# Experts with shares spread in 64-row tiles and matmuls in another order, and the state terms of a linear attention moved ahead

## The diff under test

- The state terms stand ahead of the spending of block 6, not of block 7.
- The exponential of the gap between the two top logits is a power with base e on GpSimd, in place of an activation on ScalarE; ScalarE loads its Gelu table right after the layer norm.
- Six ups instead of four come first, without the 8 filling matmuls (`keep_busy`); later ups run four ahead of where they were.
- The shares are turned by ordinary matmuls with the identity; chunk 0 goes to partitions 0 to 15 and chunk 1 to 64 to 79 of `share_T`, which GpSimd has zeroed. The spreading matmuls contract over 64 rows each, in two different row tiles, with ups in between.
- A down waits for the gating of the same bank (`m_gated`), not for the addition.
- For the last expert the addition on VectorE is left out: `hres` and the gated outputs are both turned by matmuls that add up in PSUM.
- Shares are written to DRAM, and the output is stored, in one piece per chunk.

```diff
+            pool.wait_ge(d_spent, NB)
+            nc.gpsimd.memset(share_T[:, :], 0.0).then_inc(share_T_ready, 1)
+            pool.wait_ge(euler_set, 1)
+            pool.wait_ge(gap_ready, 1)
+            nc.gpsimd.tensor_tensor(gap_e[:, :], euler[:, :], gap[:, :], ALU.pow).then_inc(gap_exped, 1)
...
-                if j == NB - 1:
+                if j == NB - 2:
                     state_terms(0)
                     state_terms(1)
                 spend(j)
...
             def down(v):
                 e = v // NCH
                 if v >= 2:
-                    pe.wait_ge(m_added, v - 1)
+                    pe.wait_ge(m_gated, v - 1)
...
-            for u in range(4):
-                up(u)
-            keep_busy(6, 8)
-            for u in range(4, 6):
-                up(u)
+            def spread_share(v):
+                c = v % NCH
+                if v >= NCH:
+                    pe.wait_ge(share_w_ready, v - NCH + 1)
+                rows = slice(c * D, (c + 1) * D)
+                mm(bank(6 + c), C("pick_first")[rows, v // NCH * P:(v // NCH + 1) * P], chunk(share_T, c)[rows, :]).then_inc(share_w_ps, 1)
+
+            ups(0, 1, 2, 3, 4, 5)
+            pe.wait_ge(gap_ready, 1)
             down(0)
-            for u in range(6, 8):
-                up(u)
+            ups(6, 7)
             down(1)
             pe.wait_ge(share_ready, 1)
             for j in range(NB):
-                last = nc.tensor.transpose(ps[0:HALVES * E, 6 + j // 4, (j % 4) * P:(j % 4 + 1) * P],
-                                           share[:, 2 * j:2 * j + 2, :].rearrange("p h e -> p (h e)"), C("ident"))
+                at = j // 4 * D
+                last = mm(ps[at:at + HALVES * E, 6 + j // 4, (j % 4) * P:(j % 4 + 1) * P],
+                          share[:, 2 * j:2 * j + 2, :].rearrange("p h e -> p (h e)"), C("ident"))
             last.then_inc(share_turned, 1)
-            pe.wait_ge(share_T_ready, NCH)
-            for v in range(SPREAD):
...
+            ups(8, 9)
+            pe.wait_ge(share_T_ready, 1 + NCH)
+            spread_share(0)
+            spread_share(1)
+            ups(10, 11)
+            spread_share(2)
+            spread_share(3)
+            def turn(c, t):
+
+                for j in range(4):
+                    last = mm(ps[:, c, j * P:(j + 1) * P], t[:, j * P:(j + 1) * P], C("ident"), t is not y_last[c] and j == 0, t is y_last[c],
+                              skip_group_check=True)
+                return last
+
             for v in range(2, E * NCH):
                 down(v)
-                for u in (2 * v + 4, 2 * v + 5):
-                    if u < len(units):
-                        up(u)
+                ups(2 * v + 8, 2 * v + 9)
+                if v >= (E - 1) * NCH:
+                    c = v % NCH
+                    pe.wait_ge(m_added, (E - 2) * NCH + c + 1)
+                    turn(c, chunk(hres, c))
             for c in range(NCH):
-                pe.wait_ge(m_added, (E - 1) * NCH + c + 1)
-                for j in range(4 * c, 4 * c + 4):
-                    last = nc.tensor.transpose(ps[:, c, (j % 4) * P:(j % 4 + 1) * P], hres[:, j * P:(j + 1) * P], C("ident"))
-                last.then_inc(final_turned, 1)
+                pe.wait_ge(m_gated, (E - 1) * NCH + c + 1)
+                turn(c, y_last[c]).then_inc(final_turned, 1)
...
-            act.wait_ge(gap_ready, 1)
-            A_(gap_e[:, :], gap[:, :], ACT.Exp).then_inc(gap_exped, 1)
+            nc.scalar.preload_act_table(ACT.Gelu)
...
                 if u == 7:
                     act.wait_ge(share_turned, 1)
+                    act.wait_ge(share_T_ready, 1)
                     A_(chunk(share_T, 0)[0:HALVES * E, :], bank(6)[0:HALVES * E, :], ACT.Copy).then_inc(share_T_ready, 1)
-                    for w in range(SPREAD):
+                if u in (9, 11):
+                    for w in (u - 9, u - 8):
                         act.wait_ge(share_w_ps, w + 1)
                         A_(share_w[w], bank(6 + w % NCH), ACT.Copy).then_inc(share_w_ready, 1)
...
-                order.did(STT(y_part[:, v % 2, :], bank(4 + v % 2), W("moe_b2")[:, e:e + 1], gate, ALU.add, ALU.mult))
-                order.wait()
                 if v >= 2:
                     dve.wait_ge(m_added, v - 1)
+                STT(y_part[:, v % 2, :], bank(4 + v % 2), W("moe_b2")[:, e:e + 1], gate, ALU.add, ALU.mult).then_inc(m_gated, 1)
+                if e == E - 1:
+                    continue
+                dve.wait_ge(m_gated, v + 1)
                 TT(chunk(hres, c), chunk(hres, c), y_part[:, v % 2, :], ALU.add).then_inc(m_added, 1)
...
+            for c in range(NCH):
+                sp.wait_ge(final_tok, c + 1)
+                for half in range(HALVES):
+                    at = half * COLS + c * CH
+                    sp.dma_start(out[0, at:at + CH, :].rearrange("(j p) d -> p j d", p=P),
+                                 out_tok[:, 4 * c:4 * c + 4, half * D:(half + 1) * D]).then_inc(stored, 16)
```

More of the change, by code:

```diff
@@ L8 @@
+import math
 from contextlib import ExitStack
@@ L241, in build @@
         gap = sb("gap", [P, NT])
+        euler = sb("euler", [P, NT])
         gap_e = sb("gap_e", [P, NT])
@@ L253, in build @@
         y_part = view(3, CH)
+        y_last = [y_part[:, c, :] for c in range(NCH)]
         share_wide = [chunk(wide[:, k * COLS:(k + 1) * COLS], c) for k in range(E - SPREAD // NCH) for c in range(NCH)]
@@ L360, in build @@
         m_added = sem("m_added")
+        m_gated = sem("m_gated")
+        euler_set = sem("euler_set")
         final_turned = sem("final_turned")
@@ L495, in _ @@
                 sp.dma_start(lb[:, :], layer_b[i]).then_inc(layer_b_in, 16)
-            sp.wait_ge(share_T_ready, NCH)
-            sp.dma_start(share_dram.rearrange("h e t -> (h e) t"), share_T[0:HALVES * E, :]).then_inc(share_row_out, 16)
-            sp.wait_ge(share_row_out, 16)
+            sp.wait_ge(share_T_ready, 1 + NCH)
+            for c in range(NCH):
+                sp.dma_start(share_dram.rearrange("h e t -> (h e) t")[:, c * CH:(c + 1) * CH],
+                             chunk(share_T, c)[c * D:c * D + HALVES * E, :]).then_inc(share_row_out, 16)
+            sp.wait_ge(share_row_out, 16 * NCH)
             for k in range(E - SPREAD // NCH):
@@ L502, in _ @@
                                  share_dram[half, k + SPREAD // NCH, :].partition_broadcast(D)).then_inc(share_in[k], 16)
[L503 to L507, removed]
+            for c in range(NCH):
+                sp.wait_ge(final_tok, c + 1)
[3 more added lines that the diff above has]
+                                 out_tok[:, 4 * c:4 * c + 4, half * D:(half + 1) * D]).then_inc(stored, 16)
+            sp.wait_ge(stored, 16 * HALVES * NCH)
         @block.gpsimd
@@ L532, in _ @@
                     nc.gpsimd.tensor_tensor(f_rstd_sb[:, g, :], f_sumsq[:, g, :], minus_half[:, :], ALU.pow).then_inc(f_rstd, 1)
+            nc.gpsimd.memset(euler[:, :], math.e).then_inc(euler_set, 1)
             for b in range(4):
@@ L930, in down, with ups @@
                 last.then_inc(m_down, 1)
-            for u in range(4):
-                up(u)
-            keep_busy(6, 8)
-            for u in range(4, 6):
-                up(u)
+            def ups(*which):
+                for u in which:
+                    if u < len(units):
+                        up(u)
+            def spread_share(v):
[6 more added lines that the diff above has]
+            pe.wait_ge(gap_ready, 1)
             down(0)
-            for u in range(6, 8):
-                up(u)
+            ups(6, 7)
             down(1)
@@ L1504, in _ @@
             dve.wait_ge(share_turned, 1)
-            V.tensor_copy(chunk(share_T, 1)[0:HALVES * E, :], bank(7)[0:HALVES * E, :]).then_inc(share_T_ready, 1)
+            dve.wait_ge(share_T_ready, 1)
+            V.tensor_copy(chunk(share_T, 1)[D:D + HALVES * E, :], bank(7)[D:D + HALVES * E, :]).then_inc(share_T_ready, 1)
             for v in range(E * NCH):
@@ L1568, in make_consts @@
     c["vocab"] = np.stack([p, p + P, f], 1)
-    c["pick_first"] = np.concatenate([p[:, None] == p[None, :] // D * E + e for e in range(SPREAD // NCH)], 1)
+    c["pick_first"] = np.concatenate([p[:, None] % D == p[None, :] // D * E + e for e in range(SPREAD // NCH)], 1)
     c["iota_e"] = np.broadcast_to(np.arange(E)[None, :], (P, E))
```

## The computation

```python
# linear attention, chunks of 128
scores = einsum('bhcd,bhed->bhce', qi, ki) * mask
intra  = einsum('bhce,bhed->bhcd', scores, vi)
inter  = einsum('bhcd,bhde->bhce', qi * q_dec, S)      # the state terms
S_new  = blk * S + einsum('bhcd,bhce->bhde', ki * k_dec, vi)
out    = (intra + inter) @ w_proj + b_proj

# experts
xn = layernorm(x)
logits = xn @ Wr + br
top_vals, top_idx = top_k(logits, 2)
w = softmax(top_vals)
w_full = sum_k w_k * one_hot(top_idx_k)                # the shares
for e in range(8):
    h = gelu(xn @ W1[e] + b1[e])                       # up: 64 -> 128
    y = y + (h @ W2[e] + b2[e]) * w_full[..., e, None] # down: 128 -> 64
return x + y
```

## Baseline

| | |
|---|---|
| median of 3 runs | 530.72 us (529.66 to 531.15) |
| profiled execution | 531.03 us |
| its span in the trace | 528.8 us |
| TensorE matmul busy (PE) | 461.1 us, 87% |
| VectorE busy (DVE) | 336.6 us, 64% |
| ScalarE busy (ACT) | 332.4 us, 63% |
| GpSimd busy (POOL) | 150.6 us, 28% |
| mean granted TensorE clock | 0.959 |

### One profiled run, no edit

The page is one execution under the profiler, slowest core; times in us unless marked ns, Lnnn a source line. Parts: engine busy times, 40 slices in busy tenths (PEclk is TensorE's granted clock), DMA queues, the critical chain, the costliest instruction groups (busy, mean ns, idle before and its releaser), DMA issues.

```text
span 528.8 us, 9680 instructions
## 1 busy us (share of the span) xinstructions
PE 461.1 (87%) x2880; PEld 288.8 (55%) x2880; DVE 336.6 (64%) x892; ACT 332.4 (63%) x888; POOL 150.6 (28%) x157
## 2 busy tenths in 40 slices
PE   2699989888888689788799999999999988699995
PEld 1443325542442442532688888888988844364221
DVE  2266743562542642733698989989989948945574
ACT  1035664348447537455899999999999964035463
POOL 5700403000000000000377777777767712000000
PEclk9999999979979979979999999999999999998899
DMA  6478100000000000000000000000000000000821
GB/s 251 115 184 262 48 2 0 1 0 18 16 17 0 15 17 15 0 0 0 1 0 0 0 0 0 0 0 0 0 0 0 0 0 3 1 1 1 189 55 40
DMA packets 13329, 16.59 MB, mean 31 GB/s; under 512 B 3120, under 2 KB 12144, under 8 KB 13056
## 3 DMA queue, kind: packets, MB, share of 16 engines
q1 hardware_dynamic: 12656, 15.00, 10.1%
q10 hardware_dynamic: 144, 1.22, 0.6%
q0 software_dynamic: 512, 0.13, 0.2%
HBM read 15.70 MB, written 0.66 MB: 31 GB/s over the span
## 4 chain that ended last, share of the span: by engine, by line
issue 46%; PE 21%; POOL 21%; DVE 5%; ACT 3%; DMA 2%; POOLq 1%; ACTq 0%
PE ps L544 21%; POOL f_rstd_sb L532 18%; POOL ids L514 3%; DMA ids<-id_table,idx 1%; DVE act_h L1168 1%; ACT squares L990 1%; POOL wide L524 1%; DVE space L1174 1%; ACT logs L995 1%; DMA idx<-token_idx 1%; DVE space L1168 1%; POOLq L531 1%; POOLq L529 0%; DVE space L1171 0%; DVE norm_tmp L1174 0%
## 5 line engine op out<-in xcount | busy, mean ns | idle before, releaser
L532 POOL TENSOR_TENSOR f_rstd_sb<-f_sumsq,minus_half 128x4 f32<-128x4 f32 x120 | 120.8, 1007 | 211.5 <-DVE f_sumsq L1406 211.5
L544 PE MATMUL ps<-ct,space 128*128 128x128 f32 x480 | 89.6, 309 | 4.2 <-ACT space L1085 1.6
L1174 DVE SCALAR_TENSOR_TENSOR space<-ps,f_c_gain,space 128x128 f32<-128x128 f32 x240 | 73.1, 346 | 18.0 <-ACT space L1075 10.9
L544 PEld LDWEIGHTS ps<-ct,space 128*128 128x128 f32 x480 | 66.7, 188 | 17.2 <-ACT space L1085 10.3
L544 PE MATMUL ps<-f_w,space 128*128 128x128 f32 x480 | 73.2, 275 | 0.0
L1085 ACT ACTIVATE space<-space 128x128 f32<-128x128 f32 x240 | 68.2, 310 | 2.7 <-DVE space L1174 0.4
L544 PEld LDWEIGHTS ps<-f_w,space 128*128 128x128 f32 x480 | 63.0, 192 | 0.0
L1080 ACT ACTIVATE f_squares<-ps 128x128 f32<-128x128 f32 x240 | 61.6, 278 | 0.3 <-PE ps L544 0.3
L1075 ACT ACTIVATE space<-ps,f_c 128x256 f32<-128x256 f32 x120 | 55.4, 462 | 3.8 <-PE ps L544 1.2
L770 PE MATMUL ps<-ct,space 128*128 128x128 f32 x240 | 52.0, 298 | 1.2 <-DVE space L1168 1.2
L1168 DVE TENSOR_TENSOR space<-ps,f_rstd_sb 128x256 f32<-128x256 f32 x120 | 49.8, 415 | 0.8 <-POOL f_rstd_sb L532 0.8
(11 more groups left out here) (238 smaller groups left out, 693.5 us busy)
## 6 DMA issues: line engine op xcount, KB each, us to landing
space<-id_dram SPq DMA_DIRECT2D x5, 768.0 KB, 6.4
wide<-share_dram SPq DMA_DIRECT2D x12, 256.0 KB, 6.7
wide<-id_dram SPq DMA_DIRECT2D x3, 768.0 KB, 10.7
ct<-consts ACTq DMA_DIRECT2D x1, 1192.0 KB, 6.0
wt<-weights SPq DMA_DIRECT2D x1, 1150.0 KB, 8.7
la<-layer_a SPq DMA_DIRECT2D x4, 225.5 KB, 2.6
lb<-layer_b SPq DMA_DIRECT2D x4, 194.5 KB, 2.4
space<-id_dram SPq DMA_DIRECT2D x3, 256.0 KB, 4.4
```

The source lines that it names most:

```text
L532: nc.gpsimd.tensor_tensor(f_rstd_sb[:, g, :], f_sumsq[:, g, :], minus_half[:, :], ALU.pow).then_inc(f_rstd, 1)
L544: return nc.tensor.matmul(o, l, r, start=start, stop=stop, **kw)
L1174: return V.scalar_tensor_tensor(out=o, in0=a, scalar=s, in1=b, op0=op0, op1=op1)
```

## A guess before measuring

VectorE was taken to set the pace at the second attention's end, TensorE in the experts. Terms summed to 2.65 us, with the clock 3.6 us in all, giving 527.1 us, range 525.5 to 529.0.

## Timing with the edit

The kernel now needs 1.1% less time.

The changed kernel takes 525.8 us (median of 4 runs, 522.67 to 526.02), the kernel before 530.93 us (median of 4, 529.66 to 531.34). The ratio is 0.9894 with a 95% interval of 0.9853 to 0.9935: faster by 1.1%, or 5.6 us on the 530.72 us of before. By that ratio the time is 525.1 us (522.9 to 527.3 by the interval), a little under the forecast's lower bound of 525.5 us. The span fell from 528.8 to 523.6 us, the mean granted TensorE clock rose from 0.959 to 0.969.

What follows compares the result with a forecast made beforehand.

Steps and rivals of the forecast that it cites:

- State terms earlier: End of the second attention: placed in TensorE's idle time before block 6, they move everything behind them up by some 0.75 us.
- Gelu no longer held back: Start of the experts: with the table loaded during the layer norm, ups 4 and 5 start earlier, about 1.1 us gained.
- spreads 1.7 from two concurrent pairs: Experts, spreading of the shares: four spreads take 2.2 us as two concurrent pairs instead of 3.82 with waits, 1.7 gained.
- filled wait 0.8: Experts: the turned ups fill the wait of about 0.8 us for the shares' copy.
- turning -0.8: Experts: turning the shares as full matmuls costs some 0.8 us more.
- A half-clock stretch of 3.4 us: Behind the gaps of the spread, TensorE at 1.2 GHz loses 1.7 us; filled gaps may avoid it, a bit over half counted.
- Tail: End of the kernel: four turnings of about 1.0 us replace gate, addition, transpose and a Gelu wait, 1.4 us lost.
- Stores by chunk: End of the kernel: stores by chunk overlap the last copies, 0.5 us gained.
- The counter-case: Experts: slow GpSimd power makes shares 1 to 2 us late, a further half-clock stretch costs 1.7 us, kernel at 531.0 us.

## Looking back

### Why the prediction had the side right and the size too small

The main cause of the gain is in the experts (from the first up to the end of the last output copy), in two pieces. The larger is the block that turns and spreads the shares: with it put back, the experts took 45.00 us in place of 41.85, and the kernel 529.71 us in place of 525.8. Of those 3.15 us, 1.83 vanished with the spreads over 64 rows instead of 16 and nothing else of the block changed (43.17 us, kernel 525.91 us): some 1.5 us of them are a stretch at half clock and some 0.35 an up that starts while the last spread runs. The other 1.32 are the ups between the spreads; the kernel's medians without them, 526.73 and 525.91 us, lie too near 525.8 to show it. The second piece is the earlier Gelu table: with the exponential back on ScalarE the experts took 44.10 us, 2.25 more, and the kernel 528.52 us. By the medians of the whole kernel the two pieces are worth 3.9 and 2.7 us, more than the 5.1 us between the medians of before and after; they show the side, and the sizes here are those of the traces.

Point by point:

- **State terms earlier, 0.75 us forecast.** Right in size where it can be read. At a half-clock stretch in the stage, the old order took 8.20 and 8.21 us from the last scores to the projection, the new one 7.50 in the two kernels where it began as late, 2.6 us after the last scores. Without such a stretch the new order took 6.23 us in four kernels. The profiled pair differs by 1.97 us because before had the stretch and after had not, which is 1.27 of it. Of the eight kernels traced with the new order four had a stretch there, and so had both with the old one; two are too few to say whether the order makes it rarer. On its own the move measured 530.42 against 530.87 us, a ratio of 0.9985 (0.9956 to 1.0014), which is not clear of zero.
- **Gelu no longer held back, 1.1 us forecast: mis-sized, 2.24 measured.** This is the first step that failed. The forecast read the term off the start of ups 4 and 5, which it let move from 482.89 to 481.5 us, where the first four ups had ended before; that is 1.4 us, booked as 1.1, and those four ups had run at 1.2 GHz. What was held back was the first Gelu: it started 3.40 us behind the first up before and 1.16 after, 2.24 less, and the first down moved by as much. With the first ups at 1.2 GHz the term was 1.3 us (8.85 to 7.55 us from the first up to the shares' turning, in the kernel with the experts' change alone); at the full clock 2.24 (8.85 to 6.61). The old order took 8.85 us at either clock: it waited for the table, and the half clock hid behind that wait.
- **Shares: spreads 1.7 from two concurrent pairs, filled wait 0.8, turning -0.8, together 1.7 us.** The total is right, its parts are not, and that they add up is luck. The block took 5.56 us before, and 5.93 after with four ups in it that are worth 2.07: 3.86, so 1.70 less. But nearly all of it is the filling. With the ups taken out from between, the experts took 43.27 us, 1.42 more, though the spreads still stood in two row tiles; with one row tile and transposes besides they took 43.17 us. So the pairs without the filling gained nothing over the old shape: four spreads take 3.42 us, as they wait for ScalarE's copies, and not 2.2. The turning took 1.50 us against 1.04, so 0.5 more and not 0.8.
- **A half-clock stretch of 3.4 us, counted as a bit over half of 1.7 us: the second step that failed.** The forecast put it down to gaps and took its end for a chance. The kernel with both gaps open again (0.78 and 0.68 us idle) and 64 rows kept a granted clock of 1.00. The stretch stood in all four traces with spreads over 16 rows and in none of the six with 64 rows. So in these traces it was part of the change, worth some 1.5 us where the rows alone were changed and up to 1.7 by half of a stretch of 3.4 us. All four traces with 16 rows had the gaps as well; whether 16 rows with the gaps filled would lose the clock, no run shows. The Trainium skill ("TensorE: Matmul & The Clock Gate", "What's actually happening") says that the clock is granted by how busy the array has been of late. Counted by the time that matmuls take, this doesn't tell apart the two kernels with the old block that differ in their rows alone: both were busy for 4.23 and then 5.00 us in the two stretches of 5 us around the spreads, and were granted 0.69 with 16 rows and 1.00 with 64 in the second. The same page ("Part 4: PE-mode transpose") says that work in transpose mode does not count as busy in the same way. By that rule the old block's eight transposes would have been the cause; the traces here don't bear it out as the whole cause, as the half clock stayed with matmuls in their place and went with the transposes kept and 64 rows.
- **Tail, -1.4 us.** Right against before: a turning of hres between the last two downs (1.16 us), and 3.51 us from the last down's end to the last copy's end against 2.86 (0.65), less the Gelu wait of 0.43 that is gone, make 1.4. But with the old tail put back alone, the experts took 41.34 us against 41.85, so the new tail costs only 0.5 us beside the rest of the change: the last downs now come close together, and VectorE's last gates and additions would end last.
- **Stores by chunk, 0.5 us forecast.** 0.9 measured, from the last copy to the end of the span (4.21 to 3.34).
- **The counter-case** was a slow power on GpSimd that makes the shares late and TensorE idle. Its 16 columns took 2.90 us, not four times 1.0, the shares were ready 0.25 us later than before relative to the first up, and TensorE had its second down to do until then.

With the measured terms the sum is 0.7 + 2.2 + 1.7 - 1.4 + 0.9 + 1.7 (clock behind the spreads) = 5.8 us, beside the 5.6 us of the measured ratio; the last term is half of the 3.4 us stretch of before. The forecast's 3.6 us lacks 1.1 in the Gelu term, 0.75 in the clock and 0.4 in the stores.

What stays open: what decides the stretches in the attention, which come in some executions and not in others with the same order, whether 64 rows or something short of it is enough, and what the whole kernel gains from them beyond the stretch that was traced. That a table load of 1.28 us is hidden is seen in the trace. The Trainium skill ("ScalarE: Activation LUTs", "What ACT_TABLE_LOAD costs") gives about 1283 ns for the load, and the trace agrees; it adds about 1380 ns of drain for a switch, which doesn't show here, as in the kernel before the Gelu started 0.02 us behind the load's end (481.75 us).

### What to carry to other kernels

When a clock stretch lies in the rows that a forecast sums, work out each term at both levels: a wait that hides a slow stretch is worth more once the stretch is gone, and an end time read at half clock is too late. A few small matmuls over few rows went with a lower clock of what follows here; where such a stretch stands behind them, try them over more rows, with zeros in the rest, as well as filling the gaps. And fill the waits before counting on two matmuls side by side: a pair gains nothing while the next one waits for its bank. Free the engine that stands first in a new stage (here ScalarE's table) while the stage before still runs.

### What the runs showed of the hardware that was not expected

- Four spreads (eight TensorE instructions) over 16 rows went with 3.4 to 6.8 us at 1.2 GHz in all four traces that had them, from 2 to 5 us after the first spread's start on. Four over 64 rows, 48 of them zero, went with none in six traces. In the pair that differs in nothing else TensorE was busy for equally long, and the mean granted clocks of the runs were 0.954 to 0.966 with 16 rows and 0.970 to 0.971 with 64.
- A power of 16 columns took 2.90 us on GpSimd, one of 4 columns 1.01 us. A straight line through these two, an estimate, gives 0.16 us for a column on top of 0.38.
- Identical code ahead of the feed-forward stage ended anywhere from 255.7 to 260.5 us in the traces of ten kernels, more than most of the terms argued about here. A term is therefore better read between two anchors of one stage than from the whole time.
